# One product for the query and key weights, statistics kept in PSUM, and two buffer sets for the last pair's FFN tiles, in a one-core image and text encoder

## Chip, core and metric

The kernel runs on one core of a Trainium2 chip. The metric is the time of the whole launch on the device in microseconds; three runs of the kernel before took 1188.54, 1190.64 and 1191.99 us, median 1190.64 us. A profiled execution is a run of its own, with its own time.

## What is computed

32 images (3 x 224 x 224) and 32 texts (128 tokens of 192) go in, 32 x 325 tokens of 192 come out. Per image:

```python
# image embedding ("tok"), 14 x 14 patches, 192 channels
loc  = dwconv(gelu(conv16(x)))                 # 3x3 depthwise taps, then a 192x192 pointwise layer
glob = conv(gelu(dwconv(gelu(conv(wavelet_packet(x))))))
h = (1 - gate) * loc + gate * glob
h = relu(dwconv(h)); h = relu(dwconv(h)); h = dwconv(loc + h)
t = layernorm(tokens of h); t = concat([cls, t])          # 197 tokens
h = concat([t, txt])                                      # 325 tokens
# attention without softmax, a band of 64 keys
q, k, v = (gelu(a @ w1 + b1) @ w2 + b2 for each of q, k, v)   # a = layernorm(h)
h = h + layernorm((q k^T / SCALE * mask) v)
# feed forward with int8 activations and ternary weights
up, gate = split(bitlinear(layernorm(h), w_in))
h = h + bitlinear(silu(gate) * up, w_out)
```

`bitlinear` is an RMS norm, a per-token scale to 127 steps, rounding, and a product.

## The kernel before, in words

Images are worked in 16 pairs. Channels 0 to 127 of each image fill 128 partitions ("A"); channels 128 to 191 of both images share one tile ("B", image 0 in partitions 0 to 63, image 1 in 64 to 127). Every engine has its own instruction queue, and its order is written out by hand in a function `turn(it, par, on)` (L400 SyncE, L660 TensorE, L999 ScalarE, L1527 VectorE, L1877 GpSimd). A turn holds one step of up to eight pairs: `on[k]` says that pair `it - k` takes part. There are 23 turns; in the middle all pairs' stages lie in one another.

Stages of a pair, in order:

- The embedding (`embed_chunk` L456): three outputs of six f32 products of 392 columns, from one image buffer x_sb that is loaded a pair at a time (`load_x` L352, which waits until the last embedding of the pair before has been computed).
- Five depthwise layers G, L, F1, F2, F3. Their nine taps run on VectorE for the A part, as a sum in PSUM bank pAcc (`taps` L1252, each tap waits for the one before), and for the B part as nine products on ScalarE (`products` L861) that GpSimd adds (`sum_products` L1779). Pointwise layers follow on TensorE (`square` L436); `mix` (L1291) and `add_loc` (L1303) join them. F3 (`layer_F3` L643) gives tokens, one image after the other.
- Token layer norm, class token and text loads (`load_cls` L394, `load_txt` L383 on SyncE), input statistics (`input_bn` L1338), transposes (L505).
- Attention: first layers qw1, kw1, vw1 and second layers qw2, kw2 (`mlp_wide` L484, `mlp_half` L496). `mlp_wide` is two products over 128 rows, then two over 64 rows each, on the upper and the lower half of the array. `queries_out` (L840) writes the queries with their bias into q2, whose B part is laid out twice with zeros, so that `scores` (L526) can run 128-row products per image; `values` (L514) uses zero-padded weights in the same way. The results of this stage alternate between banks 4 and 5, and a unit can be written once the one two before it is read (`unit_free` L477). `scores_out` (L1493) multiplies by the mask.
- FFN, in tiles of 128 tokens: five per pair, and a sixth one in pairs 11 and 15 (LEFT) that takes the tokens that the others leave over; `join` (L374) moves rows together by DMA. A tile's chain: round_tokens (L915) on ScalarE; transposes (L560) on TensorE; rounded_tokens (L938); `ffn_in` (L574) into banks pUP and pGT; gate_tanh (L944) on ScalarE; gated (L1460) and lifted (L1477) on VectorE; hidden_scale (L1768) on GpSimd beside mean_square (L950) on ScalarE; hidden_root (L1775) on GpSimd; hidden_round steps 0 to 4 (L1228) on VectorE; round_hidden (L925); hidden transposes (L585), into pUP; rounded_hidden (L930); `ffn_out` (L597) into pGT; finished (L1467); store. There is one set of these buffers. So the hidden transposes of tile n wait until tile n+1 is lifted (f_y, L591), and the token transposes of tile n+1 until tile n is lifted (L566).
- The per-token scale of a pair is made once per pair by token_scale_0 to 3 (L1399 to L1458), with two roots on GpSimd (L1850, L1854). The statistics mv_a, mv_y, mv_tok and the scale's twelve rows sm lie in SBUF.

The weights are made ternary at the start (L1503), on VectorE in turn 2.

## Time and profile before

| | us |
|---|---|
| runs | 1191.99, 1188.54, 1190.64 |
| median | 1190.64 |
| the profiled execution | 1191.17 |
| its span, first to last instruction | 1189.3 |
| busy: TensorE / VectorE / ScalarE / GpSimd | 1056.8 / 994.8 / 928.6 / 788.0 |

The profile is of one execution. TensorE's products are PE, its weight loads PEld, VectorE DVE, ScalarE ACT, GpSimd POOL, SyncE SP. A product of f32 operands shows as two records. Products are pipelined, so their length is read from one start to the next, not from the duration of a record. A line as L494 names the line of the kernel; an arrow names what ended the idle time before a group.

### The profile page before, as it was taken

The numbers are of one execution on the slowest core, as the hardware profiler recorded it, in microseconds if no ns is written. First come the engines' busy times: TensorE is split into PE (matmuls) and PEld (weight loads), VectorE is DVE, ScalarE is ACT, GpSimd is POOL, SyncE is SP. The second block draws the span as 40 slices with busy tenths as digits, with TensorE's granted clock in tenths as the row PEclk, the third lists the DMA queues.
The fourth block names the chain that finished last, engine by engine and source line by source line (L and its number), as shares of the span: only waits on it lengthen the run. The fifth ranks groups of instructions, "written<-read, shape, count | busy, mean of one in ns | idle before, by whom it ended". The sixth has DMA issues, their size and how long they took to land.

```text
span 1189.3 us, 18745 instructions
## 1 busy us (share of the span) xinstructions
PE 1056.8 (89%) x5408; PEld 723.4 (61%) x5478; DVE 994.8 (84%) x2845; ACT 928.6 (78%) x2325; POOL 788.0 (66%) x834
## 2 busy tenths in 40 slices
PE   5777999999999999999999999999999986877533
PEld 3454585758676766667676758576767654544311
DVE  0896598999999999999898999999999996856643
ACT  3565777888989898998988888989898876665533
POOL 4346477777787778777787777777778756653421
PEclk9998999999999999999999999999999998988655
DMA  8110010100101010101010101101010000000000
GB/s 329 41 48 31 18 42 9 45 12 21 47 11 57 11 53 14 53 15 53 13 47 15 53 13 31 38 11 57 11 53 18 10 10 11 19 8 16 12 10 15
DMA packets 23685, 41.12 MB, mean 35 GB/s; under 512 B 3648, under 2 KB 20384, under 8 KB 21280
## 3 DMA queue, kind: packets, MB, share of 16 engines
q1 hardware_dynamic: 23584, 39.93, 10.0%
q8 instruction: 45, 0.74, 0.3%
q14 instruction: 56, 0.46, 0.1%
HBM read 31.02 MB, written 7.99 MB: 33 GB/s over the span
## 4 chain that ended last, share of the span: by engine, by line
PE 76%; ACT 8%; DVE 8%; issue 3%; POOL 2%; SPq 1%; DMA 1%; DVEq 0%; POOLq 0%; ACTq 0%
PE bank L462 15%; PE bank L492 7%; PE bank L581 6%; PE bank L494 5%; PE bank L440 5%; PE bank L441 4%; PE bank L503 3%; PE bank L502 3%; PE bank L522 2%; PE bank L603 2%; PE bank L523 2%; PE bank L651 2%; PE bank L444 2%; PE bank L443 2%; PE bank L445 2%
## 5 line engine op out<-in xcount | busy, mean ns | idle before, releaser
L1288 DVE SCALAR_TENSOR_TENSOR bank<-padA,c_col,bank 128x406 f32<-128x406 f32 x560 | 359.2, 642 | 10.8
L462 PE MATMUL bank<-x_sb,w_emb 128*128 128x392 f32 x576 | 220.0, 510 | 20.1 <-ACT padA L824 17.8
L879 ACT ACTIVATE prod<-padB,c_col 128x196 f32<-128x196 f32 x432 | 176.3, 449 | 19.4 <-DVE padB L1300 15.1
L462 PEld LDWEIGHTS bank<-x_sb,w_emb 128*128 128x128 f32 x576 | 105.7, 195 | 75.2 <-ACT padA L824 19.7
L1773 POOL TENSOR_TENSOR yg<-y_f,c_gout 128x512 f32<-128x512 f32 (+1 forms) x82 | 104.6, 1276 | 67.5 <-DVE y_f L1484 52.2
L879 ACT ACTIVATE early<-padB,c_col 128x196 f32<-128x196 f32 x288 | 114.6, 448 | 6.7 <-POOL accB L1804 6.2
L1789 POOL TENSOR_TENSOR prod<-prod 128x392 f32<-128x392 f32 x48 | 48.9, 1019 | 76.4 <-ACT prod L879 76.4
L581 PE MATMUL bank<-w_in,xq 128*128 128x512 bf16 (+2 forms) x258 | 77.1, 414 | 19.8 <-ACT xq L942 13.8
L1464 DVE SCALAR_TENSOR_TENSOR ya<-th,bank 128x512 f32<-128x512 f32 (+1 forms) x82 | 55.8, 681 | 41.0 <-ACT th L948 41.0
L948 ACT ACTIVATE th<-bank,sm 128x512 f32<-128x512 f32 (+1 forms) x82 | 56.2, 685 | 33.7 <-PE bank L581 32.2
L492 PE MATMUL bank<-xT,w_sq 128*128 128x325 f32 x192 | 68.1, 466 | 6.3 <-ACT hk L832 5.4
L1278 DVE TENSOR_SCALAR bank<-padA,c_col 128x406 f32<-128x406 f32 x80 | 51.1, 638 | 26.4 <-ACT padA L824 21.9
L440 PE MATMUL bank<-accA,w_sq 128*128 128x196 f32 x256 | 67.8, 346 | 4.0 <-issue 1.8
L1786 POOL TENSOR_TENSOR prod<-prod 128x392 f32<-128x392 f32 x48 | 49.0, 1021 | 28.5 <-ACT prod L879 28.5
L1766 POOL TENSOR_TENSOR s<-s,c_mhalf 128x1 f32<-128x1 f32 (+1 forms) x82 | 45.5, 555 | 33.1 <-ACT s L955 33.0
L581 PEld LDWEIGHTS bank<-w_in,xq 128*128 128x128 bf16 (+2 forms) x328 | 30.9, 103 | 59.9 <-issue 21.2
L928 ACT ACTIVATE r<-yg,s 128x512 f32<-128x512 f32 (+1 forms) x82 | 58.5, 713 | 10.7 <-DVE s L1250 10.7
L441 PE MATMUL bank<-accB,w_sq 128*128 128x196 f32 x256 | 63.1, 328 | 0.0
L936 ACT ACTIVATE yq<-bank 128x512 bf16<-128x512 f16 (+1 forms) x82 | 48.1, 587 | 18.1 <-PE bank L593 17.9
L893 ACT ACTIVATE xh<-h_sb,nm_a,rs_a 128x192 f32<-128x192 f32 (+1 forms) x144 | 57.0, 485 | 5.9 <-POOL nm_a L1811 5.8
L1237 DVE TENSOR_REDUCE s<-yg 128x1 f32<-128x512 f32 (+1 forms) x82 | 55.6, 678 | 4.4 <-POOL yg L1773 4.3
L440 PEld LDWEIGHTS bank<-accA,w_sq 128*128 128x128 f32 x256 | 43.1, 189 | 25.5 <-issue 21.0
(223 smaller groups left out, 3097.5 us busy)
## 6 DMA issues: line engine op xcount, KB each, us to landing
x_sb<-xt SPq DMA_DIRECT2D x16, 1176.0 KB, 5.4
out<-o_sb SPq DMA_DIRECT2D x64, 96.0 KB
w_sq<-squares SPq DMA_DIRECT2D x1, 3840.0 KB, 16.1
h_sb<-txt SPq DMA_DIRECT2D x32, 51.8 KB
out<-o_sb SPq DMA_DIRECT2D x32, 48.0 KB
h_sb<-txt SPq DMA_DIRECT2D x32, 44.2 KB
w_in<-win SPq DMA_DIRECT2D x1, 1024.0 KB, 18.1
h<-h SPq DMA_DIRECT2D x16, 48.0 KB, 1.9
```

Source lines behind the costliest of these rows:

```text
L440: mm(dstA[img], w[:, AA, :], chunks[img], start=True, stop=False)
L441: done = mm(dstA[img], w[:, B0A + img, :], chunks[2], start=False, stop=True)
L462: done = mm(pE[:, 0:2 * N_PATCH], w_emb[:, k, m, :], x_sb[:, k, :], start=k == 0, stop=k == KC - 1)
L492: mm(dst[c], w[:, AA, :], src[:, c, :], start=True, stop=False)
L494: mm(dst[c], w[HALF[c], B0A + c, :], src[HALF[c], 2, :], start=False, stop=True).then_inc(at_full, 1)
L581: done = mm(dst[0:m, :], xq[:, c, 0:m], w_in[:, c, half * HID:(half + 1) * HID], start=c == 0, stop=c == 1)
L879: made = go(grid(prod[ACC[s] ^ 1][:, k, :]), tap_view(padB[min(s, 2)], SIDE, k), ACT.Copy, scale=tapcol(s, 1, k))
L893: done = go(xh[0:m, t, at:at + hi - lo], h_sb[0:m, n, lo:hi], ACT.Identity, bias=nm_a[0:m, n:n + 1], scale=rs_a[0:m, n:n + 1])
L928: go(r2[0:m, :], yg[0:m, :], ACT.Copy, scale=s2[0:m, 6:7], bias=MAGIC_H).then_inc(r2_ready, 1)
L948: go(th[0:m, :], pGT[0:m, :], ACT.Tanh, scale=sm[par][0:m, 9, n:n + 1]).then_inc(f_th, 1)
L1288: v.scalar_tensor_tensor(grid(acc if k == TAPS - 1 else run), tap_view(pad, ROWS_A, k), tapcol(s, 0, k), grid(run), ALU.mult, ALU.add).the ...
L1773: g.tensor_tensor(yg[0:m, :], y_f[0:m, :], c_gout[0:m, :], ALU.mult).then_inc(f_yg, 1)
```

## The change

- The products q k^T use (W_q2 W_k2^T) in one: at the start `query_key_weights` (TensorE) and `query_key_blocks` (VectorE) replace kw2 by the product of both weights and make three bias vectors. The second query layer, `queries_out` and q2 go; the scores are taken between k2 and the first layer's hq. What the query bias gives per key is computed as nine small products a pair (in `scores`), saved by `key_offsets` and added in `scores_out`.
- `values` of the first two token tiles, `scores` and `layer_F3` take both images together: two products over 128 rows, then two over 64 rows each. Units are 23 instead of 26 a pair, so their bank depends on the pair too (`unit_bank`).
- mv_a, mv_y, mv_tok and four rows of the token scale move to the free columns of pAcc. The token scale has six steps after its root instead of twelve in all, and one root.
- The mean square takes its scale before the sum; ScalarE's second step becomes an add of epsilon on GpSimd.
- In the last pair, tiles alternate between two sets: banks pUP, pGT and pA, pB, and buffers in memory that x_sb and w_emb no longer need. Its waits on the neighbour tile go (`alone`).
- All five orders are written anew. TensorE's is told in words below; on SyncE, `join` comes first in the turn and `load_cls` after `load_x`; on VectorE, ScalarE and GpSimd most steps have other neighbours. The fold at the start uses banks 1 and 2.

```diff
+R_AT = SEAM + P + ROWS[2] + ROWS[2]
+OWN = 68
-F1_STEPS, S2_STEPS, WQ_STEPS, GATE_STEPS = 16, 6, 14, 8
+F1_STEPS, S2_STEPS, WQ_STEPS, GATE_STEPS, QK_STEPS = 10, 6, 15, 8, 3
+def side(f, n):
+    return n % 2 if last(f) else 0
+def alone(f, n):
+    return last(f) and n > 0
+        own = pAcc[:, ROWS_A * SIDE:ROWS_A * SIDE + OWN]
+        mv_a, mv_y = (own[:, i * 2 * NT:(i + 1) * 2 * NT].rearrange("p (n s) -> p n s", s=2) for i in range(2))
+        mx_f, t_f, mm_f, inv_f = (own[:, 4 * NT + 8 + i * NT:4 * NT + 8 + (i + 1) * NT] for i in range(4))
+        ups, gts = [pUP, pA], [pGT, pB]
...
             def turn(it, par, on):
+                odd = 1 - par
+                if on[5]:
+                    join(it - 5, odd)
                 if on[6]:
+                    store(it - 6, 1)
                     store(it - 6, 2)
+                if on[3]:
+                    load_txt(it - 3)
...
                 if on[0]:
                     if not first(it):
                         load_x(it)
+                if on[3]:
+                    load_cls(it - 3)
                 if on[5]:
                     store(it - 5, 0)
-                if on[4]:
-                    join(it - 4, par)
-                if on[5]:
-                    store(it - 5, 1)
...
+            def scores(a):
+                took(a, U_K2 + 2)
+                unit_free(a, U_SC)
+                for t in range(TILES):
+                    r = unit_bank(a, U_SC)[0:ROWS[t], R_AT + 2 * t:R_AT + 2 * t + 2]
+                    mm(r, hk[:, 2, tok_cols(t)], c_qk[:, 0:2], start=True, stop=False)
+                    for img in range(2):
+                        mm(r[:, img:img + 1], hk[:, img, tok_cols(t)], c_qk[:, 2:3], start=False, stop=img == 1)
+                unit_free(a, U_SC + 1)
                 at = 0
                 for t, n in ((0, SEAM), (1, P + ROWS[2]), (2, ROWS[2])):
-                    mm(dst, k2[:, img, tok_cols(t)], q2[:, img, q], start=True, stop=False)
-                    done = mm(dst, k2[:, 2, tok_cols(t)], q2[:, 2 + img, q], start=False, stop=True)
+                    for img in range(2):
+                        mm(dst[img], k2[:, img, tok_cols(t)], hq[:, img, q], start=True, stop=False)
+                    for img in range(2):
+                        done = mm(dst[img], k2[HALF[img], 2, tok_cols(t)], hq[HALF[img], 2, q], start=False, stop=True)
+                        if t == 2:
+                            done.then_inc(at_full, 1)
...
             def rounded_hidden_transposes(f, n):
                 pe.wait_ge(r2_ready, tile_no(f, n) + 1)
-                if last(f) and n == NF:
-                    pe.wait_ge(f_yq, tile_no(f, n))
-                else:
+                if not last(f):
                     pe.wait_ge(f_y, (tile_no(f, n) + 2) * 2)
...
+            def query_key_weights():
+                pe.wait_ge(s_cst, ALL_CONSTS)
+                cut = (slice(0, P), slice(0, DB))
+                for i, name in enumerate(("qw2", "kw2")):
+                    w = w_sq[:, SQUARES.index(name)]
+                    mm(pT[i][:, 0:P], w[:, AA, :], c_id[:, :], start=True, stop=True)
...
+                done.then_inc(s_qk, 1)
+                pe.wait_ge(s_qkw, 2)
+                for half in range(2):
+                    for o in range(2):
+                        mm(pT[0][:, half * D:(half + 1) * D], t_k2[cut[o], o, half * P:(half + 1) * P],
+                           t_q2[cut[o], o, 0:D], start=o == 0, stop=o == 1)
...
             def hidden_root(f, n):
+                m, s = rows_of(f, n), side(f, n)
+                pool.wait_ge(f_ss, tile_no(f, n) + 1)
+                g.tensor_scalar(s2s[s][0:m, 1:2], s2s[s][0:m, 0:1], RMS_EPS, None, ALU.add).then_inc(f_e, 1)
                 pool.wait_ge(f_e, tile_no(f, n) + 1)
-                root(s2[0:rows_of(f, n), 1:2]).then_inc(rr_h, 1)
+                root(s2s[s][0:m, 1:2]).then_inc(rr_h, 1)
...
+            def key_offsets(a):
+                dve.wait_ge(at_full, a * UNITS + U_SC + 1)
...
+                v.tensor_scalar(r_key[:, 0:2, :], src[:, 0:2, :], c_qk[:, 6:7], None, ALU.add)
+                v.tensor_scalar(r_key[0:n2, 2, :], src[0:n2, 2, :], c_qk[0:n2, 6:7], None, ALU.add).then_inc(r_saved, 1)
```

TensorE's turn after the change, in words: local embedding of pair it-2 in three chunks, between them FFN-in 0, values, the last tile of pair it-7; token transposes 1, FFN-in 1, scores, hidden transposes 0, F1, FFN-out 0, mixed values between tiles 1 and 2, G, first embedding of pair it-1 (BB) around tile 3, transposes, W2, F2, the query and key first layers with the second embedding (GA) between them, L, value layer, the key product, F3 of pair it-3, key product's half, token transposes 0 of pair it-5. Before, BB and a third of GA lay in the pair's first turn, the rest of GA and the local embedding in its second, and F3 at the start of its fourth. In turn 2 the weight product stands behind the first embedding of pair 1 and ahead of GA of pair 1 and L of pair 0. On VectorE it stands behind the ternary weights and ahead of mix of pair 0.

## Rows read from the trace of the kernel before

**Rows 1.** The page, part 4: the chain that ended last, by engine.
```profile
PE 76%; ACT 8%; DVE 8%; issue 3%; POOL 2%; SPq 1%; DMA 1%; DVEq 0%; POOLq 0%; ACTq 0%
```

**Rows 2.** Windows: length, then busy us (instructions) of each engine, granted clock, DMA.
```profile
326.76:390.37 63.61, 62.78 (x335) 44.08 (x340) 59.78 (x176) 56.77 (x145) 48.30 (x51) 1.00 0.10 32
...
263.00:899.00 636.00, 627.75 (x3341) 440.78 (x3389) 598.60 (x1754) 567.64 (x1431) 483.08 (x501) 1.00 0.10 32
```

**Rows 3.** Windows of turn 18 and of the last two turns, same columns.
```profile
966.60:1029.10 62.50, 48.95 (x258) 31.98 (x262) 49.39 (x156) 45.98 (x113) 39.49 (x40) 0.92 0.05 13
...
1136.90:1189.30 52.40, 22.21 (x89) 8.64 (x90) 19.15 (x55) 20.68 (x47) 10.80 (x12) 0.50 0.04 12
```

**Rows 4.** Timeline, TensorE and its weight loads, second query layer: start, us, group.
```profile
384.26 1.29 PE L492 MATMUL bank<-hq,w_sq 128*128 128x325 f32 x4
385.48 0.82 PE L494 MATMUL bank<-hq,w_sq 64*128 64x325 f32 x4
386.23 0.60 PE L440 MATMUL bank<-accA,w_sq 128*128 128x196 f32 x2
386.67 0.49 PE L441 MATMUL bank<-accB,w_sq 128*128 128x196 f32 x2
387.00 0.50 PE L440 MATMUL bank<-accA,w_sq 128*128 128x196 f32 x2
...
388.75 0.77 PE L502 MATMUL bank<-hq,w_sq 128*64 128x325 f32 x4
...
390.10 0.28 PE L570 MATMUL bank<-c_id,r 128*128 128x128 f16 x2
...
386.23 0.30 PEld L440 LDWEIGHTS bank<-accA,w_sq 128*128 128x128 f32 x2 [0.45 <-issue]
```

**Rows 5.** Timeline, TensorE, the product of three columns at the start.
```profile
42.56 0.28 PE L658 MATMUL bank<-c_ws,c_ones 128*128 128x3 f32 x2
42.70 0.58 PE L462 MATMUL bank<-x_sb,w_emb 128*128 128x392 f32 x1
```

**Rows 6.** Groups by line, VectorE, token scale: busy us, mean ns | idle before.
```profile
L1452 DVE TENSOR_TENSOR sm<-sm 128x6 f32<-128x6 f32 x16 | 12.0, 748 | 0.5
...
L1451 DVE TENSOR_TENSOR sm<-sm 128x6 f32<-128x6 f32 x16 | 7.2, 448 | 0.0
...
L1439 DVE TENSOR_SCALAR sm<-sm 128x6 f32<-128x6 f32 x16 | 2.7, 171 | 0.5
```

**Rows 7.** Groups by line, ScalarE's removed steps and GpSimd's small product.
```profile
L955 ACT ACTIVATE s<-s,sm 128x1 f32<-128x1 f32 (+1 forms) x82 | 24.2, 295 | 2.7
...
L844 ACT ACTIVATE q<-bank,c_col 128x325 f32<-128x325 f32 x32 | 17.0, 531 | 2.0 <-PE bank L494 2.0
...
L1811 POOL TENSOR_TENSOR nm_a<-nm_a,rs_a 128x6 f32<-128x6 f32 x16 | 3.2, 202 | 1.2
```

**Rows 8.** Waits of SyncE's queue: us in total, times, longest.
```profile
SPq L356 <- PE bank L462: 202.1, 14, 33.1
```

**Rows 9.** Timeline, the start: VectorE's steps around the ternary weights, TensorE's first transposes.
```profile
45.62 0.23 DVE L1514 CAST c_id<-c_id 128x128 f16<-128x128 f32 x1
...
55.10 0.75 DVE L1298 SCALAR_TENSOR_TENSOR padA<-bank,c_gate,mixA 128x196 f32<-128x196 f32 x2
...
112.19 0.55 PE L510 MATMUL bank<-c_id,xh 128*128 128x128 f32 x3 [1.02 <-ACT xh L893]
```

**Rows 10.** Timeline, the last pair's tiles.
```profile
1144.65 1.89 PE L581 MATMUL bank<-w_in,xq 128*128 128x512 bf16 x4 [0.48 <-ACT xq L942]
...
1152.39 1.89 PE L581 MATMUL bank<-w_in,xq 128*128 128x512 bf16 x4 [0.47 <-ACT xq L942]
...
1154.32 0.69 ACT L948 ACTIVATE th<-bank,sm 128x512 f32<-128x512 f32 x1 [1.64 <-PE bank L581]
1154.90 0.71 ACT L928 ACTIVATE r<-yg,s 128x512 f32<-128x512 f32 x1
...
1156.59 0.58 PE L593 MATMUL bank<-c_id,r 128*128 128x128 f16 x4 [2.31 <-DVE y_f L1484]
```

More of the change, by code:

```diff
@@ L4 @@
 from contextlib import ExitStack
+import math
 F32 = mybir.dt.float32
@@ L518, in values @@
                     took(a, U_V1 + 2)
[L519 to L530 removed]
+                for u in units[late:]:
+                    unit_free(a, u)
@@ L574, in ffn_in @@
             def ffn_in(f, n):
-                m = rows_of(f, n)
+                m, s = rows_of(f, n), side(f, n)
                 pe.wait_ge(f_xq, tile_no(f, n) + 1)
-                if not (first(f) and n < 2):
+                if not (first(f) and n < 2 or alone(f, n)):
                     pe.wait_ge(f_yq, tile_no(f, n) - 1)
-                for half, dst in ((0, pUP), (1, pGT)):
+                for half, dst in ((0, ups[s]), (1, gts[s])):
                     for c in range(2):
-                        done = mm(dst[0:m, :], xq[:, c, 0:m], w_in[:, c, half * HID:(half + 1) * HID],
+                        done = mm(dst[0:m, :], xqs[s][:, c, 0:m], w_in[:, c, half * HID:(half + 1) * HID],
                                   start=c == 0, stop=c == 1)
@@ L597, in ffn_out @@
             def ffn_out(f, n):
-                m = rows_of(f, n)
+                m, s = rows_of(f, n), side(f, n)
                 pe.wait_ge(f_yq, tile_no(f, n) + 1)
-                if not (first(f) and n == 0):
+                if not (first(f) and n == 0 or alone(f, n)):
                     pe.wait_ge(f_out, tile_no(f, n))
                 for c in range(4):
-                    done = mm(pF[0:m, :], yq[:, c, 0:m], w_out[:, c, :], start=c == 0, stop=c == 3)
+                    done = mm(outs[s][0:m, :], yqs[s][:, c, 0:m], w_out[:, c, :], start=c == 0, stop=c == 3)
                 done.then_inc(f_o, 1)
```

1148 lines of the change are left out of this document (607 added, 541 removed).

## Prediction

> **What bounds the kernel now.** I read four views in this order. The chain that ended last is TensorE for three quarters of the span [rows 1]. The windows by turn say where: ten turns between 263 and 899 us take 63.6 us each at the full granted clock, with TensorE busy for 62.8 of 63.6 us, VectorE for 59.8 and ScalarE for 56.8 [rows 2]. The reader should see that the middle is a TensorE queue with hardly a gap, so a product removed there shortens a turn by its own length, and that VectorE is only 3.8 us behind it. From turn 17 on this ends: turn 18 takes 62.5 us with TensorE busy for 49, and from 1137 us the clock is granted at half (the 1.2 GHz level) with every engine busy for under half of the time [rows 3]. There chains count, not sums. The start is a chain too.
>
> **TensorE in a turn.** The second query layer goes. Its wide part runs from 384.26 to 386.23 us and its half part from 388.75 to 390.10 us, 1.97 + 1.35 us. The product behind the wide part needs 0.44 us to the next start where its like needs 0.33 (386.67 to 387.00), so 0.11 more is owed to it: 3.43 us go [rows 4].
>
> The key offsets come: nine products a turn with one or two moving columns. The nearest row is the 128x3 product at 42.56 us, behind which the next starts after 0.14 us [rows 5]: 9 x 0.14 = 1.26 us. Bounds: nothing, if weight loads hide them, and 9 x 0.33 = 3.0 us, if each costs as much as a 196-column product [rows 4].
>
> Seven groups a turn (three in the scores, two each in the values and in F3) now run two full products and then two 64-row halves, where four full products ran. Only the wide layer shows such a group: four 325-column products in 1.97 + 0.11 = 2.08 us, where four at the rate of 0.33 us per 196 columns would take 2.19. The weight loads behind the halves stall for 0.45 us [rows 4]. So pairing gains 0.35 us in the halves and in this kernel loses 0.24 at the two changes: from the first product to the first half 1.22 us instead of 1.09, plus the 0.11. With 192 columns the gain shrinks to 0.21 and the loss stays: -0.03 a group, -0.17 with 69 columns, -0.35 a turn. If all of it scales with columns, it is +0.4; if the 0.2 us by which the halves miss a full overlap is fixed as well, -1.0. I take a cost of 0.2, near the middle reading.
>
> The Trainium skill ("TensorEngine Tiling (Array Packing)", Key Properties) says that a change of tiling mode drains the engine, which speaks against these groups; the stalled weight loads agree. The same skill ("TensorE: Matmul & The Clock Gate", Part 3) says that products in different row groups run side by side; by that rule the group would save nearly one whole product, and the trace shows a third of that in net.
>
> Net: -3.43 + 1.26 + 0.2 = -2.0 us a turn, 63.6 to 61.6. From the first transposes at 112 us to the end of turn 16 that is about twelve and a half turns, and turn 17 is half bound by TensorE: 13 x 2.0 = **-26 us**. By the bounds a turn runs from -3.8 to +0.6.
>
> **VectorE in a turn.** Six of twelve small steps of the token scale go: one of 0.45 us and five like the 0.17 us one, 1.3 us together. One of the six that stay takes 0.75 us, and with its result in PSUM I let it fall to the 0.2 of its like [rows 6], 0.55 less. Two key-offset steps add 0.4 (by the same rows); the masks take a scalar at the same number of elements, nothing. PSUM as home of the statistics: between -0.6 and +1 us (22 small steps, 0.05 each); I take nothing. About 58.3 us, under 61.6. The order also interleaves taps with other work: nothing, hidden behind TensorE.
>
> **ScalarE and GpSimd.** ScalarE loses two 0.53 us reads and the two half reads of the queries, and five steps of 0.295 us [rows 7]: 3.6 us a turn, off the path. GpSimd loses one root a turn and gains five adds of 0.2 us (nearest: the small product [rows 7]) and one more; its wait for the square moves ahead of the add, with later sums behind it. Zero on the path while GpSimd is busy for 48 of 63.6 us [rows 2]; if that cover goes, ScalarE's tap products wait for it.
>
> **SyncE.** The join's three DMAs move to the head of the turn, ahead of four or five stores and the four text loads, and wait there for GpSimd's sum; the stores feed no engine for two tiles, the text none for most of a turn. The class tokens now queue behind the image load, which waits up to 33.1 us for the last embedding product [rows 8]. Behind the class tokens stands VectorE's input statistics. The local embedding that frees the image buffer is now the first work of a turn and done some 8 us into it (three chunks of four 196-column lengths, 1.32 us, and about 4 us of other products, by the rate of [rows 4]), and scores and input statistics come later than that. Price: nothing; 3 to 4 us a turn on VectorE if the order slips.
>
> **Start.** The weight product is new: twelve identity products (0.22 us each by columns), eight of 192 columns (0.33), ten tiny ones, with VectorE's four copies before the second batch and eleven after it (some 0.15 to 0.4 each; the nearest row has 0.23 for 128x128 [rows 9]). VectorE does this between the ternary weights and the mix at 55.1 us; TensorE stands at the product until then, with pair 1's embedding and the local layer behind it, on which the mix waits. That is 4 us of copies, 3 of TensorE, 5 until the mix; the earlier first taps (the embedding's output no longer waits for GpSimd's sum) give back 5: +7. VectorE is the bound from there to the first transposes at 112 us [rows 9], so it stays. Bounds +2 to +14; I take **+8 us**.
>
> **End.** In the other half of turn 17 and in turns 18 to 20 TensorE's query layer and the token scale lie on the chain: 3.43 us and about 1 us of VectorE's, less the key offsets: 3 us x 3.5 = **-10.5 us** (0 to -20; turn 18 has the 62.5 us of [rows 3], and much of them is no query layer). For the last pair, hidden transposes no longer wait for the next tile's lift. Tiles now follow each other every 7.74 us: tanh at 1154.32, gate, lift, transposes at 1156.59 [rows 10]. With two buffer sets ScalarE's order still puts the next tanh ahead of this tile's rounding, which ends at 1155.61; the transposes could start then, 0.94 us earlier, and the loop closes over ffn-out, finish and the tile after next as before. So a tile comes every 6.8 us: 5 x 0.94 = **-4.7 us**, not half the time.
>
> **Sum.** 1191.2 (the profiled execution's own time: span 1189.3 and 1.9 around it) - 26 + 8 - 10.5 - 4.7 = 1158.0. The median of the runs, 1190.6, is 0.5 below that execution: I say **1157.5 us**.
>
> **Rivals.**
> - Packing works fully. If the two halves run wholly side by side, a group saves a whole product: 6 x 0.33 + 0.12 = 2.1 us a turn instead of a cost of 0.2. Taken in full over 13 turns that is 30 us, but VectorE at 58.3 stops it at about 59.6: 26 us, 1132 us. Against it: the 2.08 us group [rows 4].
> - VectorE or a queue in front of it becomes the bound. Its 58.3 us and the 3.8 us it idles now make 62.1; with one more microsecond from the class tokens the turn stays near 63: -8, +8, -10.5, -4.7: 1176, and 1184 if the steady turn keeps all of its 63.6. For it: the two engines stand so close [rows 2].
> - Slower: the small products and the mode changes cost more than the query layer. At 3.0 us for the offsets and 1.0 for the groups the turn grows by 0.6: +8, the start +14, the end only -12 in all: 1201 us. It decides from 3.8 us a turn on, where the end just pays for the start. Against it: the 0.14 us row [rows 5].
> - The two buffer sets do nothing, because the in-order queues keep the tile at 7.7 us: 1162 us.
>
> **How the numbers follow.** Forecast 0.50, full packing 0.10, VectorE or its queue 0.22, slower 0.10, no tile gain 0.08. A measurement of this kernel tells 0.3%, 3.6 us, from no change. Some of the VectorE case reaches that band: faster 0.85, same 0.05, slower 0.10. The range takes in full packing, the forecast and the VectorE case: 1130 to 1184.
>
> **What would show it.** Right: steady turns of 61.6 us with TensorE still without gaps; nine products of about 0.14 us before each scores block; VectorE near 58 us a turn; transposes of pair 0 near 120 us; the last tiles 6.8 us apart. Wrong: turns under 60 us (packing pays), turns over 63 with TensorE gaps released by VectorE or the class-token load, or a start that costs 15 us and more.

## The result, and the profile after

The changed kernel takes 1184.56 us (median of 4 runs, 1183.86 to 1185.03) where the kernel before takes 1190.86 us: a ratio of 0.9952, 95% interval 0.9939 to 0.9964. It is faster by 6.3 us, a fifth of what was forecast, and just outside the range.

To see where the forecast's 33 us went, the span of both profiled executions is cut at the same three events: the first transposes of pair 0, those of pair 13, and the first FFN-in of the last pair.

| stretch | before | after | change | forecast |
|---|---|---|---|---|
| start to the first transposes of pair 0 | 112.2 | 124.7 | +12.5 | +8 |
| to those of pair 13 | 816.5 | 798.5 | -18.0 | -26 |
| to the last pair's first FFN-in | 208.2 | 209.6 | +1.4 | -10.5 |
| to the end | 52.4 | 49.3 | -3.1 | -4.7 |

Every stretch came out worse, and the third by the most. The windows of the changed kernel: a steady turn, the three stretches between the first transposes of pairs 13, 14 and 15 and the last pair's first FFN-in, and the tail. Columns as in [rows 2].

```profile
487.91:550.22 62.31, 61.64 (x345) 41.26 (x344) 58.32 (x172) 54.01 (x135) 48.94 (x56) 1.00 0.10 32
...
923.20:994.75 71.55, 56.12 (x308) 38.41 (x307) 55.95 (x172) 47.28 (x114) 42.71 (x49) 0.90 0.05 13
994.75:1052.85 58.10, 46.29 (x252) 30.03 (x251) 39.97 (x138) 35.44 (x83) 35.36 (x39) 0.91 0.05 14
1052.85:1132.82 79.97, 47.93 (x246) 26.83 (x245) 40.71 (x148) 38.63 (x85) 33.96 (x34) 0.76 0.04 12
1132.82:1182.10 49.28, 22.58 (x90) 8.79 (x90) 19.51 (x55) 19.11 (x40) 12.34 (x18) 0.50 0.05 13
```

A steady turn is 62.3 us (forecast 61.6, before 63.6 [rows 2]) with TensorE busy for 61.6 and VectorE for 58.3, as forecast. The second row is the odd one: 71.6 us from pair 13 to pair 14 at a mean granted clock of 0.90, where the kernel before takes 67.3 us at 1.00:

```profile
928.67:995.99 67.32, 55.43 (x320) 39.17 (x321) 59.92 (x179) 50.26 (x124) 44.19 (x45) 1.00 0.05 14
```

**The start.** The timeline of VectorE from the ternary weights to the mix of pair 0, then TensorE's in the same time.

```profile
46.20 0.56 DVE L1628 TENSOR_SCALAR w_out<-w_out 128x768 bf16<-128x768 f32 x1
...
48.56 0.41 DVE L1590 COPY r<-bank 64x256 f32<-64x256 f32 x1
56.89 0.29 DVE L1594 COPY w_sq<-bank 128x128 f32<-128x128 f32 x1 [7.92 <-PE bank L737]
...
58.83 0.15 DVE L1604 COPY c_qk<-bank 128x3 f32<-128x3 f32 x1
64.88 0.75 DVE L1369 SCALAR_TENSOR_TENSOR padA<-bank,c_gate,mixA 128x196 f32<-128x196 f32 x2 [5.89 <-ACT locB L1062]
...
49.03 2.69 PE L729 MATMUL bank<-y_f,r 128*128 128x192 f32 x8 [2.88 <-DVE r L1590]
51.64 2.12 PE L734 MATMUL bank<-c_col,r 128*128 128x1 f32 x8
53.69 2.12 PE L734 MATMUL bank<-c_col,y_f 128*128 128x1 f32 x8
55.75 1.10 PE L737 MATMUL bank<-c_qk,c_ones 128*128 128x1 f32 x4
```

The ternary weights end at 46.8 us, 8.3 us earlier than before, and the mix comes at 64.9, 9.8 us later [rows 9]. Between them VectorE works for 4 us and stands for 13.8: once for the products, once for the local layer behind them. The products themselves take 7.8 us: 2.6 us for four of 192 columns (eight records) and 5.1 us for ten of one column. TensorE had stood for 2.9 us waiting for VectorE's copies, and from 50.4 us on it was granted 0.50; a product of one column takes 0.51 us there and 0.22 in the steady turn.

**The steady turn.** TensorE's timeline: the nine small products ahead of the scores; one packed group of the values; and the one place where TensorE waits for VectorE.

```profile
522.57 0.81 PE L568 MATMUL bank<-w_v,hv 128*128 128x192 f32 x4
523.32 0.60 PE L570 MATMUL bank<-w_v,hv 64*128 64x192 f32 x4
523.84 0.92 PE L568 MATMUL bank<-w_v,hv 128*128 128x192 f32 x4
...
530.80 0.28 PE L581 MATMUL bank<-c_qk,hk 128*128 128x2 f32 x2
530.94 0.58 PE L583 MATMUL bank<-c_qk,hk 128*128 128x1 f32 x4
531.39 0.36 PE L581 MATMUL bank<-c_qk,hk 128*128 128x2 f32 x2
531.61 0.58 PE L583 MATMUL bank<-c_qk,hk 128*128 128x1 f32 x4
532.06 0.27 PE L581 MATMUL bank<-c_qk,hk 128*69 128x2 f32 x2
532.18 0.39 PE L583 MATMUL bank<-c_qk,hk 128*69 128x1 f32 x4
532.43 0.89 PE L590 MATMUL bank<-hq,k 128*128 128x191 f32 x4
...
544.11 0.49 PE L479 MATMUL bank<-accB,w_sq 128*128 128x196 f32 x2
544.94 0.38 PE L648 MATMUL bank<-c_id,r 128*128 128x128 f16 x4 [0.34 <-DVE y_f L1544]
```

From the first small product to the scores it is 1.63 us: 0.12 to 0.22 for a product of two columns, 0.22 for each of one column where 128 keys are read, 0.13 where 69 are. The first packed group takes 1.27 us from start to start, 0.75 of it until the first half product and 0.52 for the two halves, and the two groups of the values take 2.65 us, where the eight full products before took 2.67. The hidden transposes of tile 1 start 0.5 us after the product ahead of them is through (its like is followed after 0.33 us), since VectorE has not lifted tile 2.

VectorE's scale, which answers to [rows 6], in the groups by line between 425.6 and 487.9 us:

```profile
L1515 DVE TENSOR_SCALAR sm<-bank,c_ws 128x6 f32<-128x6 f32 x1 | 0.2, 224 | 0.0
L1518 DVE SCALAR_TENSOR_TENSOR sm<-sm,c_ws,bank 128x6 f32<-128x6 f32 x1 | 0.2, 221 | 0.0
```

These are the longest of the six steps behind the root; the step of 0.75 us is gone.

**Turn 17.** First what SyncE's queue waits for between 930 and 1000 us (us in total, times, longest), then the timeline of SyncE, VectorE and TensorE, then the windows around it.

```profile
SPq L419 <- POOL hb_sb L1962: 16.8, 1, 16.8
```

```profile
960.82 1.73 SPq L423 DMA_DIRECT2D h_sb<-txt  x1
962.59 1.66 SPq L404 DMA_DIRECT2D out<-o_sb  x2
...
967.98 0.42 DVE L1534 SCALAR_TENSOR_TENSOR o_sb<-bank,dq,left 120x192 f32<-120x192 f32 x1 [4.04 <-DMA out<-o_sb]
...
968.54 0.36 PE L627 MATMUL bank<-c_id,r 128*128 128x128 f16 x2 [4.21 <-DVE o_sb L1534]
969.38 1.89 PE L638 MATMUL bank<-w_in,xq 128*128 128x512 bf16 x4 [0.47 <-ACT xq L1016]
```

```profile
964.00:969.00 5.00, 0.69 (x5) 0.13 (x2) 1.02 (x3) 0.06 (x1) 2.10 (x3) 0.96 0.16 50
969.00:975.00 6.00, 5.62 (x25) 4.71 (x26) 2.98 (x9) 3.94 (x9) 3.86 (x5) 0.50 0.04 12
975.00:985.00 10.00, 10.00 (x50) 7.92 (x49) 2.73 (x10) 2.94 (x8) 3.12 (x5) 0.64 0.01 2
```

Pair 11 has a sixth tile, so its fourth tile's buffer is wanted again within the turn. VectorE finished that fourth tile at 948.6 us, but its store is issued at 962.59: the text load (L419) stands ahead of it on SyncE and waits 16.8 us for GpSimd. VectorE waits for the store's end, TensorE for VectorE, all of them for 4 us; and when TensorE starts again, it is granted half the clock, and FFN-in takes 1.89 us where it takes 1.03 in a steady turn.

**The last tiles.** The timeline of TensorE and ScalarE around one tile of the last pair.

```profile
1146.64 1.89 PE L638 MATMUL bank<-w_in,xq 128*128 128x512 bf16 x4 [0.47 <-ACT xq L1016]
...
1148.57 0.69 ACT L1022 ACTIVATE th<-bank,sm 128x512 f32<-128x512 f32 x1 [1.64 <-PE bank L638]
1149.16 0.71 ACT L1002 ACTIVATE w_emb<-w_emb 128x512 f32<-128x512 f32 x1
1149.92 0.61 PE L648 MATMUL bank<-c_id,w_emb 128*128 128x128 f16 x4 [1.39 <-ACT w_emb L1002]
...
1153.49 1.89 PE L638 MATMUL bank<-w_in,w_emb 128*128 128x512 bf16 x4 [0.47 <-ACT w_emb L1016]
```

The tiles follow every 6.85 us where they followed every 7.74 [rows 10], and the hidden transposes are released by the rounding (L1002), behind the next tile's tanh on ScalarE, as the prediction has it. The last step, to the left tile, is 7.61 us, because ScalarE takes tile 4's square ahead of tile 3's transposes there.

### The profile page after: what moved, and what is told of

Same layout as the page of the kernel before. It is cut to its first block and busy times, and to the rows that moved or that the text cites. A ratio compares the mean times of both kernels' runs of the same rounds, so it can differ in the third digit from the quotient of the medians.

```text
span 1182.1 us, 18959 instructions
## 1 busy us (share of the span) xinstructions
PE 1056.5 (89%) x5594; PEld 701.3 (59%) x5594; DVE 968.8 (82%) x2799; ACT 883.8 (75%) x2179; POOL 796.2 (67%) x913
## 5 line engine op out<-in xcount | busy, mean ns | idle before, releaser
L1889 POOL TENSOR_TENSOR yg<-y_f,c_gout 128x512 f32<-128x512 f32 (+1 forms) x79 | 100.4, 1271 | 69.2 <-DVE y_f L1544 69.1
L496 PEld LDWEIGHTS bank<-x_sb,w_emb 128*128 128x128 f32 x576 | 102.5, 195 | 63.0 <-issue 12.8
L953 ACT ACTIVATE early<-padB,c_col 128x196 f32<-128x196 f32 x288 | 118.8, 449 | 3.7 <-POOL accB L1923 3.6
L638 PE MATMUL bank<-w_in,xq 128*128 128x512 bf16 (+1 forms) x316 | 86.6, 399 | 8.8 <-ACT xq L1016 8.8
L1010 ACT ACTIVATE yq<-bank 128x512 bf16<-128x512 f16 (+1 forms) x79 | 46.8, 592 | 48.4 <-PE bank L648 47.2
L1022 ACT ACTIVATE th<-bank,sm 128x512 f32<-128x512 f32 (+1 forms) x79 | 53.7, 680 | 29.0 <-PE bank L638 29.0
L1349 DVE TENSOR_SCALAR bank<-padA,c_col 128x406 f32<-128x406 f32 x80 | 51.0, 637 | 18.1 <-ACT padA L903 15.0
L1002 ACT ACTIVATE r<-yg,s 128x512 f32<-128x512 f32 (+1 forms) x79 | 56.7, 718 | 10.7 <-DVE s L1321 10.6
L1943 POOL TENSOR_TENSOR y_sb<-y_sb,c_row 128x1152 f32<-128x1152 f32 x16 | 42.1, 2633 | 32.1 <-ACT y_sb L976 32.1
L1894 POOL TENSOR_SCALAR s<-s 128x1 f32<-128x1 f32 (+1 forms) x79 | 18.5, 235 | 65.2 <-ACT sq_f L1027 62.6
L638 PEld LDWEIGHTS bank<-w_in,xq 128*128 128x128 bf16 (+1 forms) x316 | 29.0, 101 | 52.6 <-ACT xq L1016 17.9
L967 ACT ACTIVATE xh<-h_sb,nm_a,rs_a 128x192 f32<-128x192 f32 (+1 forms) x144 | 60.1, 482 | 0.0
L648 PE MATMUL bank<-c_id,r 128*128 128x128 f16 (+1 forms) x316 | 32.8, 230 | 29.6 <-DVE y_f L1544 25.4
```

Source lines behind the costliest of these rows:

```text
L496: done = mm(pE[:, 0:2 * N_PATCH], w_emb[:, k, m, :], x_sb[:, k, :], start=k == 0, stop=k == KC - 1)
L638: done = mm(dst[0:m, :], xqs[s][:, c, 0:m], w_in[:, c, half * HID:(half + 1) * HID], start=c == 0, stop=c == 1)
L953: made = go(grid(prod[ACC[s] ^ 1][:, k, :]), tap_view(padB[min(s, 2)], SIDE, k), ACT.Copy, scale=tapcol(s, 1, k))
L967: done = go(xh[0:m, t, at:at + hi - lo], h_sb[0:m, n, lo:hi], ACT.Identity, bias=nm_a[0:m, n:n + 1], scale=rs_a[0:m, n:n + 1])
L1002: go(r2s[s][0:m, :], ygs[s][0:m, :], ACT.Copy, scale=s2s[s][0:m, 6:7], bias=MAGIC_H).then_inc(r2_ready, 1)
L1010: go(yqs[s][:, :, 0:m], src[:, :, 0:m], ACT.Copy, bias=-HALF_BIAS).then_inc(f_yq, 1)
```

## Experiments

Each kernel is the changed kernel with one edit, unless it says otherwise. Single executions differ by up to 3 us ahead of the first transposes (112.3 to 115.2 us in six kernels with the same start), so stretches are compared rather than spans.

### Turn 17: the text load behind the stores

```diff
 store(it - 6, 1); store(it - 6, 2)
-load_txt(it - 3)
 store(it - 6, 3); store(it - 6, 4)      # the second only where there is a sixth tile
+load_txt(it - 3)
 store(*last_tile(it - 6))
```

> On SyncE the text load of a turn is issued behind the stores of the turn's tiles 3 and 4 instead of ahead of them. Theory (turn 17 is 4 us longer than before because the store of pair 11's fourth tile stands in the queue behind a text load that waits 16.8 us for GpSimd, and VectorE waits 4.0 us for that store's buffer): the stretch between the first transposes of pairs 13 and 14 falls from 71.6 to about 67.5 us, the whole by 3 to 4 us to about 1181; the steady turns stay at 62.3 us. Rival (the 4 us of VectorE are cover for another wait that ends as late): the stretch stays above 70 us, the whole within 1 us of 1184.6; or the text itself comes late and the steady turns grow.

1173.59 us, ratio to before 0.9853 (0.9836 to 0.9871): 11 us less than the changed kernel. The stretch from pair 13 to 14 is 62.5 us instead of 71.6, pair 14 to 15 is 56.6 instead of 58.1, and the steady turn stays at 62.3. The theory is right about the place and has the price wrong by half. What is surely the edit's are the 9.0 us from pair 13 to 14: the next stretch is 55.5 to 58.3 us long in kernels that do not touch it. The windows of this kernel in the time of the two half-clock rows above:

```profile
969.00:975.00 6.00, 6.00 (x50) 4.94 (x50) 2.67 (x8) 3.21 (x7) 5.59 (x7) 1.00 0.05 15
975.00:985.00 10.00, 6.66 (x46) 5.28 (x45) 8.99 (x33) 8.60 (x23) 5.29 (x8) 1.00 0.04 12
```

Without the 4 us of standing, TensorE keeps the full clock and is through 50 instructions in the six microseconds in which it was through 25. From the token transposes to the FFN-in of the tile behind, the same work takes 18.1 us in the changed kernel (968.54 to 986.64) and 12.3 us here (966.90 to 979.19). So of the 9 us, 4.2 are the wait, and the rest comes of the half clock behind it.

### The start: the weight product a turn later

```diff
 # TensorE, turn 2
-query_key_weights()
 # turn 3
+query_key_weights()      # the transposes of the weights
 layer_F3(it - 3)
+query_key_products()     # what stood behind wait_ge(s_qkw, 2)
 # VectorE: query_key_blocks() ahead of token_biased in turn 3,
 # its second half behind input_stats; transposes(0) of pair 0 waits for it
```

> The product of the two weights moves from turn 2 to turn 3: the transposes of the weights stand ahead of F3 of pair 0 on TensorE, the products behind it, the copies on VectorE where it waits for F3 and behind pair 0's input statistics. Theory (in turn 2 it holds VectorE's mix of pair 0 from about 50 to 64.9 us, first by the copies' two idle stretches of 7.9 and 5.9 us and by TensorE at the half clock, and nothing later hides that): mix at 50 to 53 us, the first transposes of pair 0 at 112 to 116 us instead of 124.7, the whole 8 to 11 us less, 1174 to 1177. Rival (the start is bound by GpSimd's sums or by the embeddings, the mix only waits with them): the first transposes fall by less than 4 us and the whole by less than 3.

1173.26 us, ratio 0.986 (0.9836 to 0.9883). The mix of pair 0 is at 50.3 us and the first transposes at 113.3, 11.4 us earlier; the whole is 11.3 us shorter. In this kernel the mix waits for the local layer alone:

```profile
50.27 0.75 DVE L1373 SCALAR_TENSOR_TENSOR padA<-bank,c_gate,mixA 128x196 f32<-128x196 f32 x2 [4.33 <-ACT locB L1066]
```

So the product cost 11 us more where it stood than in turn 3; the result is first needed two turns later. It is not free there either, as far as can be seen: the mix is 14.6 us earlier and the transposes only 11.4, and from the one to the other it takes 63.0 us here, 59.8 in the changed kernel and 57.1 before. No run takes that apart.

### The last pair

Its tiles back on one set of banks and buffers:

```diff
 def side(f, n):
-    return n % 2 if last(f) else 0
+    return 0
 def alone(f, n):
-    return last(f) and n > 0
+    return False
 # and the last pair's waits on f_out, f_y and f_yq as in the kernel before
```

> Only the last pair is put back: its tiles share one set of banks and buffers again, with the waits on the neighbour tile. Theory (the two sets are worth what the last tiles show, 6.85 us apart instead of 7.74, and the last tile gives 0.4 us back): the time from the last pair's first FFN-in to the end grows from 44.8 to 47.9 us, the whole by 3 us to about 1187.6 us. Rival (the tiles were not the chain, something ahead of them pays it): the whole stays within 1 us of 1184.6.

1188.92 us, ratio 0.9983 (0.997 to 0.9996), 4.4 us above the changed kernel and not 3 (the 44.8 us of the expectation are not this stretch). From the last pair's first FFN-in to the end it is 53.6 us instead of 49.3, and the tiles follow every 7.75 us. The two sets are worth 4.4 us: the 4.7 of the forecast. That the table has only -3.1 is because the rest of the change makes the tail 1.2 us longer (53.6 where the kernel before has 52.4); they lie behind the last FFN-in (15.0 us to the end instead of 13.75). The five steps between FFN-ins give 3.5 of the 4.4 us, and the last of them gives nothing.

ScalarE's order in the last pair:

```diff
 # last pair only, n = 0 to 4
+round_hidden(it - 6, n)
 gate_tanh(it - 6, n + 1, par)
-round_hidden(it - 6, n)
 # and rounded_hidden(it - 6, 3) ahead of mean_square(it - 6, 4, par)
```

> In the last pair alone, ScalarE rounds the hidden tile n ahead of the tanh of tile n+1, and reads tile 3's hidden transposes ahead of tile 4's square. Theory (with two sets, ScalarE's order is what is left of the old wait: the rounding's scale is ready 1 us before the tanh's input): tiles follow every 5.8 us instead of 6.85, and the step from tile 4 to 5 loses another 0.7; 5 to 6 us less, about 1179. Rival (the chain scale, rounding, transposes, FFN-out, finish is as long whatever ScalarE does first): tiles stay 6.8 us apart and the time stays at 1184.

1182.08 us, ratio 0.9933 (0.9918 to 0.9948), 2.5 us less, half of what was expected. The first step stays at 6.99 us, the second and third are 5.77 and 5.93 as expected, but the last is about 8 us. In the trace VectorE finishes tile 3 behind the first scale step of tile 4, which waits for GpSimd. One more run, on the second combined kernel (below), moves that finish:

```diff
 # VectorE, last pair only
+finished(it - 6, 3)
 hidden_round(0, it - 6, 4, par)
```

> The second combined run with VectorE's finish of tile 3 ahead of the first scale step of tile 4 in the last pair alone. Theory (the last step of 8.0 us between FFN-ins is long because this finish stands behind a sum that waits for GpSimd): that step falls to about 6 us, the whole by 1.5 to 2 us to 1160.3. Rival (the left tile's own scale, which comes last, sets the end): the step falls and the end stays, 1162.

The last step falls from about 8 to 5.8 us and the tail from 46.8 to 45.2 us, as the theory has it. The whole does not show it (1162.27 us, ratio 0.9756, 0.9737 to 0.9774, where 1160.3 was expected): its runs lie 2.7 us apart, and in the profiled one the first transposes came 2.9 us later, more than the gain.

### What sets the steady turn

Three theories were tried: TensorE's sum, VectorE's queue, and the chains of the tiles between the engines.

**Longer by one layer.** In the second combined kernel every product of the layer with the joint weights is issued twice:

```diff
 mm(dst[c], w[:, AA, :], src[:, c, :], start=True, stop=False)
+# U_K2 only: the two half products, and both full ones again; mlp_half likewise
 mm(dst[c], w[HALF[c], B0A + c, :], src[HALF[c], 2, :], start=False, stop=True)
```

> The second combined run with every product of the key layer with the joint weights issued twice, so TensorE has 3.4 us more in a turn, as long as the query layer that the change took away. Theory (TensorE's queue sets the turn, and in turns 17 to 20 such a layer lies on the chain): the turn grows from 62.3 to 65.6 or 65.7 us, and the stretch from the first transposes of pair 13 to the last pair's first FFN-in, 200.4 us, by 8 to 10.5 us. Rival (other work covers such a layer in part): the turn grows by under 3 us, the stretch by under 5.

1215.97 us in a single execution. The turn is 65.8 us instead of 62.3: 3.48 us, the layer's length. The stretch from pair 13 to the last pair's first FFN-in grows from 200.3 to 209.2 us, by 8.9. So a layer of that length does count in full in the steady turns; behind them it counts for 8.9 us, where the forecast took 10.5 for the layer and the token scale, less the key offsets.

**Shorter by the small products.**

```diff
 # scores
-for t in range(TILES): ... mm(r, hk, c_qk, ...)      # nine products
```

> The nine small products of the key offsets are left out (the offsets are then read from the scores' own columns, so the scores miss the query bias's part). Theory (the steady turn is TensorE's, and the nine products cost what the timeline shows between their first start and that of the scores, 1.63 us): the steady turn falls from 62.3 to 60.7 us. Rival (VectorE, busy for 58.4 us with 4 us that it idles in any order, takes the turn over): the turn stays above 61.5 us with gaps on TensorE ended by VectorE.

The turn is 62.1 us: 1.63 us of TensorE's work gone, and 0.2 us shorter. TensorE now waits for VectorE's lift twice a turn, 1.44 us together, by the waits over seven turns (10.1 us, 14 times, longest 1.0). The theory fell, and VectorE seemed to be the bound.

The whole is 1172.78 us in a single execution, 11.8 less than the changed kernel, and that is not the steady turn's. The stretch behind pair 13 is 202.1 us instead of 209.6, and in all four kernels without the small products (the others are the one with shorter taps and two under Orders) it is 197.4 to 202.1. From pair 13 to 14 it is

```profile
919.59:987.00 67.41, 52.63 (x291) 34.95 (x290) 55.88 (x172) 47.40 (x114) 42.71 (x49) 0.92 0.05 14
```

where the changed kernel has 71.6: the wait for the store's buffer is still there (4.0 us), but the half clock behind it ends 6.8 us after it began instead of 13.7, and the nine products, which take 3.12 us there at the half clock (971.06 to 974.18), are gone. So they cost far more in the turns with stalls than in the steady ones. How much of it is left once the text load is moved, no run shows.

**VectorE longer.** The statistics and the scale's rows back in memory:

```diff
-own = pAcc[:, ROWS_A * SIDE:ROWS_A * SIDE + OWN]
+own = sb("own", [P, OWN])[:, :]
```

> The statistics and the rows of the token scale go back from the free columns of VectorE's bank to a tile in memory; the six steps of the scale and the one root stay. Theory (VectorE has 4 us to spare in a turn, and where these small rows lie costs or gives less than 1 us): VectorE's busy time in a steady turn goes from 58.35 to between 57.4 and 59.5 us and the turn stays at 62.3 us. Rival (the bank is what brought VectorE down from 59.8 us): VectorE is back above 59.5 us and the turn is longer by more than 0.3 us.

1212.21 us in a single execution, and most turns of 65.3 us. VectorE is busy for 61.5 us of such a turn instead of 58.4: four steps whose operands now all lie in memory take 4.2 us together instead of 0.8. The timeline shows what they wait for (two of the four, each behind GpSimd's instruction of that time):

```profile
438.61 1.02 POOL L1911 TENSOR_TENSOR prod<-prod 128x392 f32<-128x392 f32 x1
438.98 0.68 DVE L1452 TENSOR_SCALAR nm_y<-own 128x6 f32<-128x6 f32 x1
...
469.77 2.62 POOL L1962 TENSOR_TENSOR hb_sb<-h_sb,c_row 128x1152 f32<-128x1152 f32 x1
469.94 2.47 DVE L1518 SCALAR_TENSOR_TENSOR sm<-sm,c_ws,own 128x6 f32<-128x6 f32 x1
```

439.63 and 439.66, 472.39 and 472.41: the small step ends with GpSimd's instruction, and so do the other two, within 0.03 us. With `own` in the bank the same step (L1518) takes 0.22 us. The Trainium skill ("SBUF — State Buffer", Who interferes with whom) says that VectorE and GpSimd share a pair of ports as an exclusive lock, held for a whole instruction; these rows agree. Not every step with all operands in memory waits: the six averages of L1449 run from 438.45 to 438.94 us, most of it in the time of the first of these GpSimd instructions, at 0.14 to 0.17 us each.

The kernel before shows the same wait, in the step that takes 0.75 us in the mean [rows 6]. It takes 0.94 us in the twelve turns in which GpSimd's add runs beside it, ends within 0.03 us of that add, and takes 0.16 us in the other four. One of the twelve:

```profile
386.34 0.94 DVE L1452 TENSOR_TENSOR sm<-sm 128x6 f32<-128x6 f32 x1
386.23 1.03 POOL L1786 TENSOR_TENSOR prod<-prod 128x392 f32<-128x392 f32 x1
```

**VectorE shorter.** Two of nine taps over 14 of 29 rows:

```diff
-v.scalar_tensor_tensor(grid(...), tap_view(pad, ROWS_A, k), ...)
+n = SIDE if k in (3, 4) else ROWS_A
+v.scalar_tensor_tensor(grid(...)[:, 0:n, :], tap_view(pad, n, k), ...)
```

> Two of the nine taps of each layer run over 14 of the 29 rows on VectorE (the rest of their sum is left out), which takes about 0.22 us from each of ten taps, 2.2 us a turn. Theory (VectorE's queue sets the turn, with TensorE within a microsecond): the turn falls from 62.3 to 61.5 to 61.9 us and stops there at TensorE's own work, with TensorE's waits for the lift gone. Rival (a loop through all engines sets it): it stays at 62.2 us or above, or falls by the full 2 us.

The windows of 431 us in the middle, of this kernel:

```profile
430.00:861.00 431.00, 424.87 (x2353) 284.95 (x2373) 389.63 (x1178) 373.15 (x928) 338.39 (x382) 1.00 0.10 33
```

VectorE is busy for 389.63 of 431 us, 56.3 a turn instead of 58.3, and the turn stays at 62.3. VectorE's work is not the bound either; 3 us more of it lengthen the turn by 3 us, 2 us less leave it as it is.

> The shortened taps, and the nine products of the key offsets left out as well (the scores miss the query bias's part). Theory (VectorE's queue, then TensorE's): the turn falls to 60.0 to 60.6 us, about 1.5 us below short_taps and below no_offsets. Rival (a loop): within 0.3 us of short_taps.

Both left out: 61.9 us, 0.45 less than the changed kernel for 1.6 us of TensorE and 2 us of VectorE. The forecast for this run, 60.0 to 60.6, fell: the rival, a chain through several engines, is nearer.

**Orders.** Four edits of order were to fill the waits:

```diff
 # TensorE (a): hidden transposes 1 behind the mixed values of token tile 2
-rounded_hidden_transposes(it - 6, 1)
 mixed_values(it - 5, 2)
+rounded_hidden_transposes(it - 6, 1)
 # VectorE (b): taps into the waits for the tanh and for FFN-out
+taps(it - 3, F3_, 2); taps(it - 3, F3_, 3)
 gated(it - 6, 4)
-taps(it - 3, F3_, 2)
 lifted(it - 6, 4)
-taps(it - 3, F3_, 3)
 # (and the first tap of F1 ahead of finished(it - 6, 3))
 # VectorE (c): lifts ahead of taps
+lifted(it - 5, 1)
 taps(it - 1, G_, 4); taps(it - 1, G_, 5)
-lifted(it - 5, 1)
 # (and lifted(it - 5, 2) ahead of taps(it - 2, F2_, 0))
```

(a) alone:

> On TensorE the mixed values of the third token tile go ahead of the hidden transposes of tile 1, which wait there for VectorE's lift of tile 2. Theory (0.45 us of each steady turn is this wait, because the queue is in order and other work stands behind it): the turn falls from 62.3 to 61.9 us, the whole by 4 to 5 us. Rival (the next wait of TensorE takes it up, or the loop through VectorE sets the turn): the turn stays within 0.1 us of 62.3.

Turn 62.6 us, longer; 1185.14 us, ratio 0.9957 (0.9939 to 0.9976), no difference in the whole. The transposes' tile is late by the work put ahead of it: TensorE now waits 0.69 us a turn ahead of an FFN-out.

(b) alone:

> On VectorE alone, two taps of F3 go ahead of the gate product of tile 4, where VectorE waits 1.8 us for the tanh, and the first tap of F1 goes ahead of the finish of tile 3, where it waits 0.7 us. Theory (in the changed kernel VectorE, 58.4 us of work and 3.9 us that it stands, sets the turn, not TensorE): with 2.5 us of the standing filled and 0.2 to 0.5 us lost to taps that now follow each other, VectorE needs less than TensorE's 61.6 us, and the turn falls to 61.7 to 61.9 us; over 12 turns 5 to 7 us, about 1179. Rival (the turn is a loop through all engines, of which this order is one part; filling one place opens another): the turn stays within 0.1 us of 62.3 and the time at 1184.

Turn 62.3 us; 1183.92 us, ratio 0.9935 (0.9913 to 0.9956), no difference. VectorE waits less, and the lift of tile 2 is no earlier (TensorE's wait for it goes from 0.34 to 0.33 us).

(b) with the small products left out:

> VectorE's order of the run with filled places, and the nine small products of the key offsets left out as well (the scores miss the query bias's part). Theory (two engines stand within a microsecond, so taking from one alone shows little and from both shows the sum): the turn falls below both single runs, to 61.0 to 61.5 us. Rival (a loop through the tile's chain): it stays at 62.1 us, as with the offsets alone left out.

Turn 62.1 us. This kernel's timeline shows where the time goes that the products took:

```profile
529.37 1.03 PE L633 MATMUL bank<-w_in,xq 128*128 128x512 bf16 x4
...
531.28 0.67 ACT L1017 ACTIVATE th<-bank,sm 128x512 f32<-128x512 f32 x1
...
533.81 0.68 DVE L1539 TENSOR_TENSOR y_f<-ya,bank 128x512 f32<-128x512 f32 x1
...
534.63 0.38 PE L643 MATMUL bank<-c_id,r 128*128 128x128 f16 x4 [1.00 <-DVE y_f L1539]
```

FFN-in of tile 1, tanh, gate product, lift: 5.3 us from the first to TensorE's next step with the tile before. Scores and small products stand in that gap. Without the small products it is not filled, and 1.00 us of waiting takes their place.

(b) and (c) with the small products left out:

> The small products of the key offsets left out (the scores miss the query bias's part), VectorE's places filled, and the lift of tile 1 ahead of two taps of G and that of tile 2 ahead of the first tap of F2. Theory (TensorE's two waits in a turn, 1.00 and 0.45 us, both ended by VectorE's lift, come from taps ahead of the lift and are all that kept the turn at 62.1 us): the turn falls to 60.6 to 61.0 us. Rival (a loop through all engines holds it): the turn stays within 0.3 us of 62.1.

Turn 62.8 us. The two waits for the lift are gone, and TensorE waits instead for the masked scores (4.8 us in seven turns) and for GpSimd's sums (4.3 us), which the taps and masks, now later, hold up. The theory fell.

So TensorE's queue is as long as its work (61.6 us) and what it waits in it (0.7); more work lengthens the turn by its length, less work lets waits come out. The reading that fits all of these runs is that several chains between the engines are within half a microsecond of TensorE's queue; which chains they are was not shown. Which set of five orders would let it fall to TensorE's work alone stays open.

### Together

The text load, the weight product and ScalarE's order:

> The weight product in turn 3, the text load behind the stores of tiles 3 and 4, and ScalarE's order in the last pair, all three together. Theory (they act on the start, on turn 17 and on the last tiles, so what they gave one by one, 11.3, 11.0 and 2.5 us, adds up): 1184.6 less 24.8 is 1160 us, 1157 to 1163. Rival (the start's gain was lost to or shared with turn 17's store, as both move SyncE's queue): 1165 us or more.

1162.92 us, ratio 0.9771 (0.9755 to 0.9788): 21.6 us less than the changed kernel, 28 less than before; at the upper end of what was expected. What is missing from the 24.8 us lies mostly between pairs 14 and 15: 58.1 us here, 55.5 with the weight product alone moved; from pair 13 to 14 the text load gives its 9 us (8.7) here too. With VectorE's order (b), and in the turns of a sixth tile the class tokens ahead of the store of its 24 rows, which occupies SyncE for 8.06 us:

> The three changes of the combined run, VectorE's filled places, and on SyncE the class tokens ahead of the 24 row stores in the turns of pairs 11 and 15's left tile. Theory: 1162.9 less 5 to 7 us for twelve turns of 61.8 us, less up to 3 us where the class tokens stood 8 us behind row stores in turn 17: 1153 to 1158. Rival: the turn stays at 62.3 us and the tokens were not on the chain, 1161 to 1164.

1162.11 us, ratio 0.9757 (0.9733 to 0.978): no difference that can be told; the tokens were not on the chain. With (c) as well:

> The second combined run with the lifts of tiles 1 and 2 ahead of the taps. Theory (TensorE's wait of 0.33 us for the lift of tile 2 goes, the rest of the turn is TensorE's own work): the turn falls from 62.3 to 62.0 us, the whole by 3 to 4 us to about 1158.5. Rival (the lift is early enough for nothing else, or the taps now come late): turn and time stay.

1170.62 us, ratio 0.9831 (0.9811 to 0.985), turns of 62.8 us: the lifts ahead of the taps cost 0.5 us a turn with the small products too.

## Why the prediction was wrong

The forecast was 26 us too low. By its own terms:

- **SyncE, the step that failed most: about 9 of the 26 us.** The prediction saw the join move ahead of the stores and the text loads and priced it at nothing: "the stores feed no engine for two tiles". That holds in every turn but the one where a pair has a sixth tile. It listed the stores behind the join and never asked what the text load, which now stands ahead of three more of them (in the kernel before it stood behind them all), waits for: 16.8 us for GpSimd. With the text load behind the stores, pair 13 to 14 is 9.0 us shorter (8.7 with the weight product moved too), and the third stretch is 8.4 us below before (199.8 against 208.2), against 10.5 forecast. The place that it did suspect, the class tokens behind the image load, shows no wait of VectorE in the steady turn.
- **The start: 4.5 us too low.** +12.5 to the first transposes, against +8 with bounds of +2 and +14. Copies, products and the way to the mix were put at 12 us and took 18.1; the earlier taps and weights gave back 8.3, not 5; so the mix came 9.8 us later, not 7. The term that was too small is "3 of TensorE", which took 7.8. It had eight products of 192 columns, and there are four, 2.6 us; it had no price for the "ten tiny ones", and they took 5.1 us, at the half clock that followed TensorE's wait for the copies. (The transposes of the weights, 3.1 us, were done at 46.0 us, while VectorE was still at the ternary weights.) Between the mix and the transposes another 2.7 us were lost, which no step of the prediction has and no run took apart.
- **The turn: -1.3 instead of -2.0 us; over thirteen turns 8 us.** The query layer's 3.43 is right (3.48 measured by adding one like it), the number of turns too. The small products took 1.63 us, not 1.26: most of them 0.22, where the row of three columns had 0.14 [rows 5]. The groups cost 0.1 us (scores +0.2, F3 -0.1, values 0.0), where 0.2 was taken; so full packing did not come. About 0.4 us is left, most of it TensorE's new wait for the lift of tile 2, which no step had. Behind the steady turns the small products cost more: without them the third stretch is 7.5 us shorter, and the forecast took the price of a steady turn there too.
- **The two rules of the Trainium skill.** The Trainium skill ("TensorE: Matmul & The Clock Gate", Part 3) has products in different row groups run side by side. The Trainium skill ("TensorEngine Tiling (Array Packing)", Key Properties) has the engine drain at a change of mode. Here neither gains: a group of two full and two half products takes 1.33 us, mean of the values' two, and four full ones took 1.34. In the first group the two halves take 0.52 us, 0.15 less than two full products, and the two full ones ahead of them 0.75, 0.08 more. (The group of 325 columns had a net gain of 0.11 us, a fifth of a product of 0.55; the prediction's "a third" goes by a product of 196 columns.)
- **VectorE.** 58.3 us is what came. But for PSUM as home of the statistics "I take nothing" was wrong: with them in memory this order needs 61.5 us and the turn is 65.3, longer than before. The one step of 0.75 us that the prediction let fall to 0.2 [rows 6] was the sign of it, read as a single step's price and not as waiting for GpSimd. The rival in which VectorE becomes the bound gave 62.1 us, which the turn nearly is, but not for its reason: taking 2 us from VectorE leaves the turn where it is.
- **The last pair: right, but for its last step.** Tiles 6.85 us apart where 6.8 was forecast, released by the rounding, and 4.4 us by taking it back; the step to the left tile, 7.61 us, gained nothing. What the forecast did not have is 1.2 us that the tail loses behind the last FFN-in; no run says to what.
- **The rivals.** None had a wait on SyncE in turn 17. The range ended at the VectorE case, 1184, with the turn as the only thing to go wrong; it did not add a dearer start to a dearer end. That 1184.56 lies next to it is chance: that case keeps turns of 63.6 us, and they are 62.3.

## What to carry to other kernels

SyncE issues its DMAs in the order in which they are written (the stores at 962.59 us, right behind the text load that had waited 16.8): when a load that waits is moved ahead of a store, ask what the store's buffer holds up in the fullest turn, not in the usual one. A stall of TensorE can cost twice its length where its clock falls behind it (9 us for one of 4.2 here). Work that a pipeline needs only two stages later does not belong in the start, where the pipeline fills. And where several engines end a turn within half a microsecond of each other, a product taken out gives only what the next chain leaves over: 0.2 us for 1.63 here.

## What the runs showed of the hardware that was not expected

- Four small VectorE steps with all operands in memory ended with GpSimd's running instruction: 2.47 us for 128x6 numbers beside an add of 2.62 us, 0.22 us for the same step with operands in the bank. Others with all operands in memory did not wait.
- A product of one moving column takes 0.22 us from start to start at the full clock, and 0.51 us at the half one (four in 2.05 us, 51.64 to 53.69).
- A wait of 4.2 us on TensorE was followed by a granted clock of 0.50, and the 4.2 us came to 9 us of the stretch.
